# First attention of a perceiver kernel: split fp32r matmuls on the whole array, replaced by fp32 matmuls on row groups and column groups of 32

### What does this kernel compute?

```python
HEADS = 16                       # head size hd = 16
def _mha(q, k, v):               # q: (2, 128, 256); k = v = ctx_2048: (2, 2048, 256)
    qh = q.reshape(B, Sq, HEADS, hd).transpose(0, 2, 1, 3)
    ...
    scores = jnp.einsum('bhqd,bhkd->bhqk', qh, kh) / math.sqrt(hd)
    scores = jnp.where(causal[None, None], scores, jnp.asarray(MASKED_BIAS, scores.dtype))
    attn = jax.nn.softmax(scores, axis=-1)
    out = jnp.einsum('bhqk,bhkd->bhqd', attn, vh)
...
x = x + _L0_xattn_ref(_layernorm(x, axis=-1), ctx_2048, ctx_2048)
x = x + _L0_attn_ref(_layernorm(x, axis=-1), ...)      # five more layers follow
```

### Which lines change?

Scores are fp32 matmuls with 32 rows (the 16 of a head and 16 zeros). The keys of a pair of heads lie in four row groups of 32 partitions (`kq`), each with 512 keys, so the four calls of a head use four row groups; GpSimd and TensorE make this layout (`key_rows`, `turn_keys`). Weighing is fp32 with 32 output rows in one of four column groups, which `a_finish` adds with a small matmul. A head has two halves of 1024 keys, each with its own maximum and exponential; `combine_first` and `combine_second` rescale all heads of a batch at its end. Each half is transposed in two groups, one copied by ScalarE, one by VectorE, without a split. The queries are padded for all heads ahead of the stage (`turn_q`). The split keys of the second batch, which later stages still use, are made behind the last head; the step-by-step second layer moves by one or two heads.

```diff
+            for b in range(B):
+                gp.tensor_copy(q_rows[:, b, :, :, :],
+                               hn[:, b, :].rearrange("n (p d) -> n p d", d=PD).unsqueeze(2).to_broadcast([P, PAIRS, 4, PD])
+                               ).then_inc(s.reordered, 1)
+            for b in range(B):
+                pool.wait_ge((s.ctx_in0, s.ctx_in1)[b], 80)
+                if b:
+                    pool.wait_ge(s.kq_psum, PAIRS)
+                source = ctx_t[:, b, :, :].rearrange("n (g j) (p d) -> n j p g d", j=4, d=PD)
+                for j in range(4):
+                    gp.tensor_copy(key_rows[:, j, :, :, :], source[:, j, :, :, :]).then_inc(s.reordered, 1)
...
+            def turn_keys(b, p, bank):
+                pe.wait_ge(s.reordered, B + 4 * (b + 1))
+                for j in range(4):
+                    t = nc.tensor.transpose(bank[:, j * P:(j + 1) * P], key_rows[:, j, p, :, :].rearrange("n g d -> n (g d)"),
+                                            ident[:])
+                t.then_inc(s.kq_psum, 1)
...
+            for m in range(2 * B):
+                turn_q(m)
             pe.wait_ge(s.ctx_in0, 80)
             build_kT(0, ctx_t[:, 0, :, :])
-            pe.wait_ge(s.kt_hi, KT_COUNT)
-            pe.wait_ge(s.kt_lo, KT_COUNT)
+            for p in range(PAIRS):
+                if p < 4:
+                    pe.wait_ge(s.kt_lo, 4 + p + 1)
+                else:
+                    pe.wait_ge((s.kq_act, s.kq_dve)[p % 2], p // 2 - 1)
+                turn_keys(0, p, ps[:, (p % 4) * BANK:(p % 4 + 1) * BANK])
+            pe.wait_ge(s.kq_act, PAIRS // 2)
+            pe.wait_ge(s.kq_dve, PAIRS // 2)
+            pe.wait_ge(s.qpad_act, 2 * B)
+            pe.wait_ge(s.qpad_dve, 2 * B)
...
-                def a_scores(u, k, j, first=False):
-                    if j == 0:
-                        pe.wait_ge(s.qpad_ready, u + 1)
-                    if j % 2 == 0 and not first:
-                        pe.wait_ge(s.probs_ready, 2 * u - 1 + j // 2)
-                    cols = slice(j * BANK, (j + 1) * BANK)
-                    m = split_mm(ps[:, cols], qpad[:, k, 0, :], qpad[:, k, 1, :],
-                                 kT_hi[b][:, k, cols], kT_lo[b][:, k, cols], start=True, stop=True)
-                    if j:
-                        m.then_inc(s.scores_ready, 1)
...
+            def a_scores(n):
+                b, h, half = n // (2 * HEADS), n // 2 % HEADS, n % 2
+                if n < 2:
+                    pe.wait_ge(s.g_read, 2 + 2 * half)
+                else:
+                    pe.wait_ge(s.probs_ready, n - 1)
+                if b and h % 2 == 0 and half == 0:
+                    pe.wait_ge(s.kq_act, PAIRS // 2 + h // 2 + 1)
+                for j in range(2 * half, 2 * half + 2):
+                    rows = slice(j * PD, (j + 1) * PD)
+                    m = mm(ps[:, j * BANK:(j + 1) * BANK], qpad[rows, b, h // 2, h % 2, :], kq[b][rows, h // 2, :],
+                           start=True, stop=True)
+                m.then_inc(s.scores_ready, 1)
+            def a_turn(n):
+                pe.wait_ge(s.probs_ready, n + 1)
+                for step in range(2):
+                    if n:
+                        pe.wait_ge((s.pt_act, s.pt_dve)[step], n)
                     for j in range(4):
-                        at = (4 * step + j) * P
-                        m = nc.tensor.transpose(tp[:, step % 2, j * P:(j + 1) * P], probs[:, at:at + P], ident[:])
+                        at = (8 * (n % 2) + 4 * step + j) * P
+                        m = nc.tensor.transpose(tp[:, step, j * P:(j + 1) * P], probs[:, at:at + P], ident[:])
                     m.then_inc(s.pt_psum, 1)
-                def a_weigh(i, steps):
-                    u = HEADS * b + 2 * i + 1
-                    for step in steps:
-                        pe.wait_ge(s.pt_lo, NG * u + step + 1)
-                        if step == 0:
-                            pe.wait_ge(s.c_pair_ready, HPC * b + i + 1)
-                        for t in range(4 * step, 4 * step + 4):
-                            for part in (aT_p_hi, aT_p_lo):
-                                m = mm(op[0:4 * HD, 0:2 * P], c_pair[:, t, :], part[:, t, :, :],
-                                       start=t == 0 and part is aT_p_hi, stop=t == NT - 1 and part is aT_p_lo)
-                        if step == NG - 1:
-                            m.then_inc(s.pv_done, 1)
...
-                def a_body(i, first=False, last=False):
-                    for k in range(2):
-                        u = HEADS * b + 2 * i + k
-                        nxt = not (last and k == 1)
-                        fresh = first and k == 0 and b == 0
-                        if nxt:
-                            a_scores(u + 1, 1 - k, 2)
-                            a_scores(u + 1, 1 - k, 3)
-                        pe.wait_ge(s.probs_ready, 2 * u + 2)
-                        a_turn(u, 0, fresh)
-                        a_turn(u, 1, fresh)
-                        if b == 0:
-                            key_norm(0, 2 * i + k + 1)
-                        else:
-                            b_step(2 * i + k)
-                        if k == 0 and not first:
-                            a_weigh(i - 1, range(2, NG))
-                        a_turn(u, 2, fresh)
-                        a_turn(u, 3, fresh)
...
+            def a_weigh(u):
+                b, h = u // HEADS, u % HEADS
+                pe.wait_ge(s.pt_act, 2 * u + 2)
+                pe.wait_ge(s.pt_dve, 2 * u + 2)
+                if u:
+                    pe.wait_ge(s.fin_read, u)
+                for r in range(4):
+                    for j in range(4):
+                        t = 8 * (j // 2) + 2 * r + j % 2
+                        m = mm(op[j * PD:(j + 1) * PD, 0:P], ctx_t[:, b, t, h // 2 * PD:(h // 2 + 1) * PD], aT[:, u % 2, t, :],
+                               start=r == 0, stop=r == 3)
+                m.then_inc(s.pv_done, 1)
+            def a_finish(u):
+                if u == 0:
+                    pe.wait_ge(s.mask_ready, 2)
+                pe.wait_ge(s.pv_copied, u + 1)
+                mm(op[:, P:P + PD], a_out[:], sel[:, u % 2, :, :].rearrange("p f d -> p (f d)"), start=True, stop=True
+                   ).then_inc(s.fin_psum, 1)
+            def a_body(u):
+                b, h = u // HEADS, u % HEADS
+                if u + 1 < B * HEADS:
+                    a_scores(2 * u + 2)
+                a_turn(2 * u)
+                if u:
+                    a_weigh(u - 1)
+                if b == 0 and 4 <= h < 4 + PAIRS:
+                    pe.wait_ge(s.z_read, h + 1)
+                    turn_keys(1, h - 4, mp)
+                if u + 1 < B * HEADS:
+                    a_scores(2 * u + 3)
+                a_turn(2 * u + 1)
+                if u:
+                    a_finish(u - 1)
                 if b == 0:
-                    pe.wait_ge(s.w4T_ready, 4)
-                for j in range(4):
-                    a_scores(HEADS * b, 0, j, first=b == 0)
-                pe.wait_ge(s.hT_ready, 1)
-                if b > 0:
-                    pe.wait_ge(s.x_upd, HEADS * b)
-                if b == 0:
-                    key_norm(0, 0)
-                a_scores(HEADS * b + 1, 1, 0)
-                a_scores(HEADS * b + 1, 1, 1)
-                for i in range(HPC):
-                    a_body(i, first=i == 0, last=i == HPC - 1)
...
+            a_scores(0)
+            a_scores(1)
+            pe.wait_ge(s.g_read, 5)
+            key_norm(0, 0)
+            for u in range(B * HEADS):
+                a_body(u)
+            a_weigh(B * HEADS - 1)
+            pe.wait_ge(s.probs_ready, UNITS)
+            build_kT(1, ctx_t[:, 1, :, :], range(4))
+            a_finish(B * HEADS - 1)
+            b_turn_out(0)
+            build_kT(1, ctx_t[:, 1, :, :], range(4, KT_COUNT))
...
+            def copy_keys(b, p, bank):
+                act.wait_ge(s.kq_psum, PAIRS * b + p + 1)
+                sc.activation(kq[b][:, p, :], bank, ACT.Copy).then_inc(s.kq_act, 1)
...
-                def a_exp(u, k, halves, first=False):
-                    if 0 in halves:
-                        act.wait_ge(s.max_ready, u + 1)
-                        if not first:
-                            act.wait_ge(s.sum_ready, u)
-                    for half in halves:
-                        if not first:
-                            act.wait_ge(s.pt_psum, NG * u - 2 + 2 * half)
-                        cols = slice(half * KEYS // 2, (half + 1) * KEYS // 2)
-                        sc.activation(probs[:, cols], ps[:, cols], ACT.Exp, bias=neg_max[:, k, 0:1],
-                                      accum_out=row_sum[:, k, half:half + 1]).then_inc(s.probs_ready, 1)
-                def a_copy_pt(u, k, step):
-                    act.wait_ge(s.pt_psum, NG * u + step + 1)
-                    sc.activation(aT_p_hi[:, 4 * step:4 * step + 4, k, :],
```

(264 more changed lines are left out.)

250 lines of the change are left out of this document (69 added, 181 removed).

### What did one profiled run look like?

The page is one execution under the profiler, slowest core; times in us unless marked ns, Lnnn a source line. Parts: engine busy times, 40 slices in busy tenths (PEclk is TensorE's granted clock), DMA queues, the critical chain, the costliest instruction groups (busy, mean ns, idle before and its releaser), DMA issues.

```text
span 1025.8 us, 17313 instructions
## 1 busy us (share of the span) xinstructions
PE 920.7 (90%) x6021; PEld 821.7 (80%) x6021; DVE 576.5 (56%) x1464; ACT 485.8 (47%) x833; POOL 390.0 (38%) x666
## 2 busy tenths in 40 slices
PE   3978999978889978688999999999999999999856
PEld 3967887867776866568999999999999999999745
DVE  5237777757877656545454554554555445455544
ACT  3434555555655421256554454544545445455422
POOL 0002212121123200177777777777777772000000
PEclk9989999999999997699999999999999999999977
DMA  4560000000000000520111111111101110104000
GB/s 156 185 222 1 1 1 1 2 1 1 1 1 1 2 1 0 201 98 21 33 31 39 46 36 33 31 39 46 41 28 36 33 46 28 29 7 133 27 0 11
DMA packets 35037, 42.27 MB, mean 41 GB/s; under 512 B 4496, under 2 KB 28848, under 8 KB 34096
## 3 DMA queue, kind: packets, MB, share of 16 engines
q1 hardware_dynamic: 30768, 32.77, 10.2%
q0 software_dynamic: 1920, 4.72, 1.5%
q10 hardware_dynamic: 2304, 4.20, 1.1%
HBM read 33.53 MB, written 8.14 MB: 41 GB/s over the span
## 4 chain that ended last, share of the span: by engine, by line
PE 51%; DVE 2%; ACT 1%; issue 0%; DVEq 0%
PE ps_output L593 6%; PE ps_output L594 6%; PE ps_output L595 6%; PE ps_scores L595 6%; PE ps_scores L594 6%; PE ps_scores L593 5%; PE ps_transposed L1047 5%; PE ps_misc L1082 3%; PE ps_misc L979 3%; PE ps_misc L1091 1%; PE ps_misc L1072 1%; PE ps_scores L1208 1%; PE ps_transposed L986 0%; PE ps_scores L1242 0%; PE ps_output L1261 0%
## 5 line engine op out<-in xcount | busy, mean ns | idle before, releaser
L593 PE MATMUL ps_output<-c_hi,pT_hi 128*128 128x256 f32 x512 | 151.8, 296 | 0.1
L594 PE MATMUL ps_output<-c_hi,pT_lo 128*128 128x256 f32 x512 | 144.5, 282 | 0.0
L595 PE MATMUL ps_output<-c_lo,pT_hi 128*128 128x256 f32 x512 | 144.2, 282 | 0.0
L1352 ACT ACTIVATE aT_p_hi<-ps_transposed 128x512 fp32r<-128x512 f32 x128 | 71.5, 596 | 112.8 <-PE ps_transposed L822 111.8
L593 PE MATMUL ps_scores<-kT_hi,f_hi 128*128 128x512 f32 (+1 forms) x320 | 116.7, 365 | 1.3 <-DVE scores L1943 1.1
L595 PE MATMUL ps_scores<-kT_lo,f_hi 128*128 128x512 f32 (+1 forms) x320 | 113.0, 353 | 0.0
L594 PE MATMUL ps_scores<-kT_hi,f_lo 128*128 128x512 f32 (+1 forms) x320 | 112.6, 352 | 0.0
L1775 DVE TENSOR_TENSOR aT_p_lo<-ps_transposed,aT_p_hi 128x512 fp32r<-128x512 f32 x128 | 82.1, 683 | 47.0 <-ACT aT_p_hi L1352 47.0
L1428 ACT ACTIVATE ps_scores<-ps_scores,bt 128x1024 f32<-128x1024 f32 x32 | 34.8, 1087 | 136.5 <-PE ps_scores L595 136.5
L1765 DVE TENSOR_REDUCE part_max<-ps_scores 128x1 f32<-128x512 f32 (+1 forms) x96 | 82.7, 866 | 27.0 <-PE ps_scores L595 25.8
L593 PEld LDWEIGHTS ps_output<-c_hi,pT_hi 128*128 128x128 f32 x512 | 96.8, 189 | 1.1 <-issue 0.3
(11 more groups left out here) (356 smaller groups left out, 2300.6 us busy)
## 6 DMA issues: line engine op xcount, KB each, us to landing
scratch_kw<-kst ACTq DMA_DIRECT2D x16, 256.0 KB, 3.3
kwT<-scratch_kw SPq DMA_DIRECT2D x16, 256.0 KB, 2.7
ctx_t<-in_ctx_dram SPq DMA_DIRECT2D x2, 1664.0 KB
gw<-in_L_xattn_k_w_dram SPq DMA_DIRECT2D x8, 256.0 KB, 3.1
gw<-in_L_xattn_ki_w_dram SPq DMA_DIRECT2D x8, 256.0 KB, 4.0
qw<-in_L_xattn_q_w_dram SPq DMA_DIRECT2D x1, 2048.0 KB, 7.7
r_bc<-scratch_r SPq DMA_DIRECT2D x2, 1024.0 KB, 5.6
vw<-in_L_xattn_v_w_dram SPq DMA_DIRECT2D x16, 128.0 KB, 2.2
```

Source lines behind the costliest of these rows:

```text
L593: mm(o, l_hi, r_hi, start=start, stop=False, skip_group_check=not group)
L594: mm(o, l_lo, r_hi, start=False, stop=False, skip_group_check=not group)
L595: return mm(o, l_hi, r_lo, start=False, stop=stop, skip_group_check=not group)
L1352: sc.activation(aT_p_hi[:, 4 * step:4 * step + 4, k, :], tp[:, step % 2, :].rearrange("p (t n) -> p t n", n=P), ACT.Copy).then_inc(s.pt_hi, 1)
```

### How fast was the old version?

| | |
|---|---|
| median of 3 runs | 1031.24 us (1030.52 to 1032.03) |
| profiled execution, its own time | 1027.88 us |
| its span, mean granted TensorE clock | 1025.8 us, 0.959 |
| busy in the span: TensorE, VectorE, ScalarE, GpSimd | 920.7 (90%), 576.5 (56%), 485.8 (47%), 390.0 us (38%) |
| subtraction of the high part after transposes (line 1775) | 128 times, mean 683 ns |
| copy of the high part after transposes (line 1352) | 128 times, mean 596 ns |
| exponential of 1024 scores (line 1347) | 64 times, mean 1114 ns |
| transposes of `probs` (line 822) | 512 times, one instruction each |

### What happened to the run time?

Change in run time: -7.1%.

The changed kernel takes 957.74 us, median of 4 runs (955.67 to 961.32), beside 1030.95 us for the kernel before (1030.52 to 1032.03). The ratio is 0.9292 (95% interval 0.926 to 0.9325): 73 us less. The profiled execution has a span of 953.8 us at a mean granted TensorE clock of 0.958 (as a share of its full speed), 72.0 us less than before.

A forecast was written before the change was run, and what follows sets the result against it. TensorE was taken to set the pace; 0.9 us less for each of 32 heads (29 us), key transposition about even and about 4 us more at the start gave 25 to 30 us less: 1002 us, range 965 to 1055.

The forecast's parts named there:

- TensorE sets the pace: In about 270 us that the change acts on, TensorE is the limit: busy 74.99 of 80 us between 120 and 200.
- Prices without overlap: Per head, fp32 calls one after another: 3.4 us for scores and 3.4 us for weighing, 2.1 us more than before.
- The slow case: Strongest way to a slower kernel: small calls do not overlap, TensorE takes about 2 us more per head, some 1090 us.
- Overlap: Neighbouring calls in different groups overlap last with first instruction: 2.6 us scores, 1.7 us weighing, 0.4 us less a head.
- The fully overlapped case: Alternative with complete overlap of neighbouring calls: 1.7 us a head for scores and about 1 us for weighing.
- the prediction's other terms: Beside call times: idle time about 0.5 us a head less, second batch's key transposition even, regrouping keys about 4 us more.
- Idle time of about 0.5 us a head goes too: VectorE loses four subtractions and ScalarE two of four copies per head, so most of TensorE's idle time goes.
- A head: 0.9 us less: Gain for each of 32 heads from shorter TensorE work, 0.4 us, and lost idle time, about 0.5 us; 29 us in all.
- Moving the second batch's key transposition is about even: The second batch's key transposition leaves the middle of the stage for its end, with about no net effect.
- The start costs about 4 us: Regrouping the first batch's keys at the start was to cost about 4 us.

### Why the prediction had the direction and missed the size

The prediction was 1002 us with a range of 965 to 1055; the kernel takes 957.7. **The main cause of the gain: TensorE paces the attention, and fp32 calls on different row or column groups of 32 overlap completely.** A head's sixteen weighing calls take 1.08 us in four column groups and 3.68 us in one; two score calls hold TensorE 1.06 us in two row groups and 1.91 us in one. With that overlap taken away and all else kept, the changed kernel takes 1087.8 instead of 957.7 us (1080 and 1095 in its two runs), 5% more than the kernel before.

- *TensorE sets the pace.* Right. In the changed kernel it is busy 80.00 of the 80 us from 120 to 200. Each time only the overlap of TensorE's calls was cut, the kernel became 36 to 130 us longer.
- *Prices without overlap: 3.4 us a head each for scores and weighing.* Nearly right. With every weighing call in one column group 32 instructions took 3.68 us; with both score calls of a half in one row group a half held TensorE 1.91 us, 3.8 us a head. The slow case that the prediction named, about 1090 us if small calls do not overlap, is the 1087.8 us measured.
- *Overlap: only the last instruction of a call runs beside the first of the next, so 2.6 us for scores and 1.7 for weighing.* This is the step that failed. An fp32 call is two instructions, and the prediction let the second hold back the next call. In the trace four weighing instructions run at a time, and a head's weighing holds TensorE 1.0 us (169.96 to the next scores at 170.97), its scores 2.1 us (two halves of 1.06). That is 3.1 us instead of 4.3, and before it was 4.7. The missing 1.2 us are 38 us over 32 heads, most of the miss of 44. The fully overlapped case stood in the prediction as an alternative, 1.7 us for scores and about 1 for weighing, and it should have had the weight: with the prediction's other terms it makes about 955 us, below the range that was stated. The scores' 1.7 us came out as 2.1. The Trainium skill says in "TensorEngine Tiling (Array Packing)", Key Properties, that tiles operate independently and can load weights and multiply in parallel. The trace agrees: 32 instructions in 1.08 us in four column groups, 3.68 us in one.
- *Idle time of about 0.5 us a head goes too.* Right. With the copies and subtractions cut to 16 of 128 columns in the kernel before, and TensorE's work untouched, it took 1011.0 instead of 1030.5 us, 0.6 us a head. So relief of the other two engines explains about 20 of the 73 us. By the traces of both kernels it cannot be more than 28: TensorE's idle time in the attention fell from 32 to 4 us, its work by 53 us. The prediction left out that VectorE takes over two copies a head (681 ns each); this cost nothing that the trace shows, for TensorE has no idle time in the steady part.
- *A head: 0.9 us less.* It is 2.2 us in the steady part: 8.35 us before (8.1 and 8.6 in turn), 6.13 after. The 2.2 are 1.6 of scores and weighing and 0.6 of idle time.
- *Moving the second batch's key transposition is about even.* Fair. Between the batches the step from head to head fell from 25 us (an ordinary head and 17 us) to 6.1 us; the stretch behind the attention grew by 8.1 us, and eight heads now hold the regrouping of keys and take 6.71 instead of 6.13 us, 4.7 us. By these two traces that makes about 4 us less; no run tests it alone.
- *The start costs about 4 us.* Not shown. The first exponential came 1 us later than before (83.5 and 82.6 us), but the granted clock up to there was 0.96 against 0.90, and in the traces of the edited kernels, whose starts are unchanged, it came between 78.4 and 83.5 us with the new start and at 86.1 us with the old one.

The Trainium skill says in "TensorEngine Tiling (Array Packing)", Key Properties, too, that a change of the tiling mode drains TensorE. The trace agrees, with a small price: weighing instructions advance by about 0.11 us a step, and the last step before the next scores takes 0.2 us.

### What carries over to other kernels?

Where the contraction or the output of a matmul is 32 wide, put neighbouring calls into different row or column groups: here four fp32 weighing calls cost what one costs, and fp32 became cheaper than three or two split fp32r matmuls on the whole array. Price such a change twice, with no overlap and with all of it, and give the full overlap its weight even for calls that show as two instructions. Before counting on relief of other engines, read how much idle time the pacing engine has: relief can give no more than that (here 20 us of 32).

### What did the runs show that was not expected?

- With the loops swapped so that the calls of one column group follow each other, 32 instructions still took 2.46 us, not 3.68: calls of the next group start when the earlier group still has three of its eight instructions to start. Order within a head matters less (36 us) than the number of groups in use (66 us with all weighing in one).
- The first fp32 score instruction after another array shape is recorded as longer than those behind it. Of the changed kernel's 256 score instructions the median is 692 ns and the least 587 ns; with both calls of a half in one row group, where only one of four comes first, the median is 587 ns (columns: duration ns, least, median and most). The starts agree: there the second instruction follows the first by 0.53 us, the others by 0.43 us. The changed kernel's line stands first.

```profile
L830 PE MATMUL ps_scores<-kq,qpad x256: 587/692/1217, 81.1 to 278.3; 32*128 32x512 f32 x128
```

```profile
L830 PE MATMUL ps_scores<-kq,qpad x256: 587/587/1217, 79.5 to 327.6; 32*128 32x512 f32 x128
```
